# Six places for one-hot rows in the counting by source, and the edge records' writes moved to earlier stages of a four-layer graph network

## Chip, cores and metric

One core of a Trainium2 chip runs the whole kernel in one launch. The metric is the device time in microseconds (us), the median of the runs. The engines are named TensorE (PE; its weight loads PEld), Vector (DVE), Scalar (ACT), Pool (GpSimd) and SP (SyncE, which only issues DMAs here).

## What is computed

Inputs are `x` (3125 nodes x 64 features), 103,125 edges (`src`, `dst`, sorted by `dst`, self loops included), eight basis values, a type and a weight of each edge, and the weights of four layers. Each layer is added to `x` behind a layer norm and a relu:

```
h = relu(layernorm(x)); x = x + L0(h)   # two GATv2 convolutions: 4 heads x 64, gelu, then 1 x 64
h = relu(layernorm(x)); x = x + L1(h)   # e = el[src] + er[dst] + rel_w[type]; softmax over the edges
                                        #   of each dst; sum of a * h[src]
h = relu(layernorm(x)); x = x + L2(h)   # twice: h = 0.5 * h + 0.5 * segment_sum(h[src] * w, dst)
h = relu(layernorm(x)); x = x + L3(h)   # pair interaction:
p1 = tanh(p @ pp_W + pp_b)
h  = (concat(p1[src], p1[dst]) @ pi_W1 + pi_b1) @ pi_W2      # (edges, 64, 8)
i2 = tanh(sum_b(h * basis) @ ii_W + ii_b)
out = p.at[src].add(i2)                                       # added by SOURCE
```

The edges come sorted by destination, which serves layers 0 to 2. Layer 3 adds by source, so it needs its edges in another order.

## The kernel before

**Stages.** The program is a row of stages (`Stage`, line 83 on). Each has its own instruction lists for the five engines and ends in a barrier of all engines (`all_engine_barrier`, the rows of line 110). So no engine begins a stage before every engine has ended the one before. The order is: preparation and weights, `edge_slots` (the counting by source), the record loads (`rec`), two stages that build the dense matrices by cell (`edge_windows`, `dense_build`), layer 0 (node tables `tab1`, the pass over heads, node tables `tab2`, the pass `one`), layer 1 (`dense_softmax`, names `soft_`), layer 2 (`dense_gcn`, the convolution, names `gcn_`), then layer 3: `slot_p1`, the node tables `slot_uv`, `slot_pairs` and the end.

**Edge records.** The order by source is made with a table in DRAM, `edge_rows`. The 3125 nodes are cut into 98 windows of 32 source nodes (`GWINS`, `GW`), and each window has 1152 rows (`GE`). An edge's record is ten words: its destination, its place in the source window, and eight basis values. The edges lie in 825 tiles of 125 (`TILES`, `ET`). One *put* is one indirect DMA that Pool issues for one tile: 125 records of 40 bytes go to 125 rows, whose numbers stand in column `t` of `core.slot`:

```python
def put_edges(self, pool, most):                        # lines 213 to 219
    for t in self.put_order[self.put_sofar:self.put_sofar + most]:
        pool.indirect_dma_start(self.edge_rows, bass.IndirectOffsetOnAxis(ap=self.slot[:, t:t + 1], axis=0), ...
                                ).then_inc(self.put[self.put_sofar % COPIES], 16)
        self.put_sofar += 1
```

The calls of `put_edges` are spread over the program, where each takes the next `most` tiles of the list. No engine waits for a put until `slot_pairs`, whose SP waits for all of them (`wait_put`, line 3314) before its first load of `slot_rec`. The puts of before are, in order: 30 after each of the first four batches of the counting (line 3093), 0 in the record loads, 188 in `dense_build` (one or two a block, line 1885), 70 at the end of `tab1` (line 2909), 30 at the end of `tab2` (line 2921), 5 after each of 25 multiplications in the softmax (`SOFT_PUTS`, line 78; line 1985), 40 in the convolution (line 2157), 10 in `slot_p1` (line 3230), and all that are left, 242, at the end of `slot_uv` (line 3236, `TILES` as the bound).

**The counting by source** (`edge_slots`, lines 3022 to 3197) works out `core.slot`: the window's first row plus the number of earlier edges with the same source window. It takes three tiles (`J`) at a time, a *set*; there are 275 sets in five batches of 55 (`BATCH`). For set `i`:

- `heat(i)` (Vector, line 3142) compares the window numbers of 375 edges with a row of 98 numbers and writes one-hot rows, 125 x 294 in bf16, to one of the places of `hot`;
- `before(i)` (TensorE, lines 3103 to 3115: the matmuls of lines 3109 and 3112) adds the edges ahead within the set to a running sum in PSUM bank `i % 2`, and adds so much to the own window's column that it is the greatest;
- `reduce(i)` (Vector, line 3165) takes each edge's greatest column as its rank;
- `after(i)` (TensorE, lines 3117 to 3129: lines 3122 and 3125) brings the sum to the state after the whole set, takes the mark away, and counts `moved` up.

TensorE's order is before(0), before(1), after(0), before(2), after(1) and so on; Vector's is four `heat`s, then reduce(i), heat(i+4). `hot` has four places, and `heat(i)` waits for `moved`, that is for `after(i-4)`, whose place it takes. After a batch Vector turns ranks into row numbers and counts `slotted` up, and Pool, which waits for that, does its puts.

**Node tables.** `node_tables` (line 557 on) makes tables by matmul, Scalar copies and Vector subtractions, and SP stores them by thirds; its last argument `also` is what Pool does behind its fills. **Record loads** (`dense_records`): Pool fills three rows of `pad` (lines 1745 to 1747), SP stores these and the edges' types and weights as lines in DRAM, and Pool waits for ten such stores (`lined`) before its 20 gathers of line 1752. **Softmax**: per block of 125 nodes, Pool waits for Scalar's `raised`, multiplies the block's matrix (line 1983) and does its puts. **Convolution**: SP loads the matrix `dense_ew` twice, block by block (line 2152, 1562.5 KB each, six places), TensorE multiplies it by pairs of blocks (line 2173), and Pool has nothing but puts.

## Time and profile before

| | |
|---|---|
| time, median of 3 runs (lowest, highest) | 6231.18 us (6227.4, 6233.44) |
| the profiled execution's own time, its span | 6241.26 us, 6239.4 us |
| mean granted clock of TensorE | 0.824 |
| TensorE busy | 4633.2 us, 74% |
| Vector busy | 3080.1 us, 49% |
| Scalar busy | 1797.2 us, 29% |
| Pool busy | 4092.2 us, 66% |
| puts (Pool, line 216) | 825, 1014.3 us busy, 1229 ns each |

The span runs from the first to the last instruction that the profiler saw in one execution. The shares are means over stages that differ much in what they wait for, and no engine is busy all the time. Times in the rows of a timeline count from the start of the span. Puts are on Pool's line 216. A time in brackets is the engine's idle time ahead of the instruction, with what ended it; "issue" stands for time in which the engine waited for nothing that the profile shows.

### The profile page before, as it was taken

How to read it: one execution, taken by the hardware profiler on the slowest of the kernel's cores; microseconds unless marked ns; L12 is line 12 of the kernel's file. 1: busy time of each engine (PE TensorE's matmuls, PEld its weight loads, DVE VectorE, ACT ScalarE, POOL GpSimd, SP SyncE). 2: the span in 40 equal slices, each digit the busy share in tenths (PEclk: the TensorE clock that was granted, in tenths of full speed). 3: DMA queues.
4: the chain of work that ended last, by engine and by line, in shares of the span. 5: the costliest groups of instructions: out<-in, count | busy, mean ns of one | idle time of the engine just before them, and what ended most of it. 6: DMA issues, size and time to landing. Idle time of an engine off the chain costs nothing. (4 is left out here: it accounts for less than half of the span.)

```text
span 6239.4 us, 107329 instructions
## 1 busy us (share of the span) xinstructions
PE 4633.2 (74%) x41206; PEld 3107.3 (50%) x41206; DVE 3080.1 (49%) x6008; ACT 1797.2 (29%) x4764; POOL 4092.2 (66%) x3669
## 2 busy tenths in 40 slices
PE   1777499983888888747777775787830299999997
PEld 1666388862555555512222222665720266666665
DVE  3444399962666666412222223784110266666665
ACT  0000144442444444411111111121010144444443
POOL 0224299977777777667777774687067777777773
PEclk9999799977999999955555555787955699999999
DMA  3000144334555555332222222234920122212211
GB/s 82 11 2 3 35 147 146 141 105 117 138 136 138 138 138 138 84 57 52 59 57 57 58 55 48 103 116 173 376 31 4 25 58 54 56 53 55 54 53 40
DMA packets 327063, 529.55 MB, mean 85 GB/s; under 512 B 195966, under 2 KB 226748, under 8 KB 310406
## 3 DMA queue, kind: packets, MB, share of 16 engines
q0 software_dynamic: 128512, 213.37, 15.3%
q1 hardware_dynamic: 196663, 308.81, 15.3%
q8 instruction: 327, 5.36, 0.4%
q14 instruction: 175, 1.43, 0.1%
q10 hardware_dynamic: 1386, 0.58, 0.0%
HBM read 411.46 MB, written 110.39 MB: 84 GB/s over the span
## 5 line engine op out<-in xcount | busy, mean ns | idle before, releaser
L216 POOL DMA_INDIRECT edge_rows<-edge_rec,slot x825 | 1014.3, 1229 | 729.2 <-issue 362.9
L3341 POOL DMA_INDIRECT slot_far<-far_rows,slot_rec x882 | 890.6, 1010 | 353.7 <-issue 246.7
L2655 POOL DMA_INDIRECT one_src_rows<-one_rows,win_src x882 | 860.1, 975 | 296.9 <-issue 268.7
L2355 POOL DMA_INDIRECT head_src_rows<-head_rows,win_src x882 | 840.6, 953 | 276.2 <-issue 256.7
L3529 DVE TENSOR_TENSOR slot_z<-slot_ps_rep,slot_hid 128x384 f32<-128x384 f32 x1176 | 601.2, 553 | 421.6 <-PE slot_ps_rep L3384 421.6
L1899 PE MATMUL dense_ps_made<-dense_cell,dense_row 128*128 128x250 f32 x2500 | 547.8, 377 | 23.7 <-POOL dense_cell L1882 14.5
L1899 PEld LDWEIGHTS dense_ps_made<-dense_cell,dense_row 128*128 128x128 f32 x2500 | 468.0, 190 | 103.3 <-ACT dense_full L1913 35.1
L2375 PE MATMUL head_ps_m<-ident,head_src_rows 128*128 128x128 f32 x1764 | 358.8, 289 | 206.5 <-DMA head_src_rows<-head_rows,win_src 204.9
L2506 DVE TENSOR_TENSOR head_pos<-head_ps_m,head_small 128x384 f32<-128x384 f32 x588 | 300.4, 553 | 362.9 <-ACT head_small L2454 347.4
L3395 PE MATMUL slot_ps_y<-slot_z,w_z 128*64 128x192 f32 x4704 | 448.5, 333 | 0.2 <-DVE slot_z L3529 0.2
L3357 PE MATMUL slot_ps_tr<-identb,slot_hot 128*96 128x128 bf16 x882 | 139.0, 229 | 401.1 <-DVE slot_split L3520 335.2
L2674 PE MATMUL one_ps_m<-ident,one_src_rows 128*128 128x128 f32 x294 | 139.8, 475 | 362.5 <-DMA one_src_rows<-one_rows,win_src 362.5
L2375 PEld LDWEIGHTS head_ps_m<-ident,head_src_rows 128*128 128x128 f32 x1764 | 254.8, 144 | 280.1 <-DMA head_src_rows<-head_rows,win_src 252.1
L2777 DVE TENSOR_TENSOR one_pos<-one_ps_m,one_small 128x384 f32<-128x384 f32 x98 | 54.7, 558 | 641.1 <-ACT one_small L2742 634.5
L2454 ACT ACTIVATE head_small<-head_ps_m 128x384 f32<-128x384 f32 x588 | 254.6, 484 | 387.7 <-PE head_ps_m L2377 387.6
L3395 PEld LDWEIGHTS slot_ps_y<-slot_z,w_z 128*64 128x64 f32 x4704 | 312.5, 137 | 84.6 <-issue 50.9
L2377 PE MATMUL head_ps_m<-head_spread,head_xr 96*128 96x128 bf16 x1764 | 327.5, 224 | 0.0
L3357 PEld LDWEIGHTS slot_ps_tr<-identb,slot_hot 128*96 128x96 bf16 x882 | 98.2, 122 | 425.0 <-DVE slot_rest L3518 335.4
L1882 POOL TENSOR_TENSOR dense_cell<-dense_same,dense_weight 128x1250 f32<-128x1250 f32 x125 | 285.0, 2280 | 21.5 <-DVE dense_same L1858 18.3
L2021 PE MATMUL soft_ps_flat<-soft_share,soft_aug 125*65 125x125 f32 x1250 | 287.7, 406 | 0.9 <-POOL soft_share L1983 0.9
L3142 DVE TENSOR_TENSOR slots_hot<-iota_row,slots_own 125x294 bf16<-125x294 f32 x275 | 127.9, 466 | 300.6 <-PE slots_ps_run L3125 300.6
L3449 ACT COPY slot_spread<-slot_ps_tr 96x384 bf16<-96x384 bf16 x294 | 139.7, 475 | 445.0 <-PE slot_ps_tr L3358 403.0
(353 smaller groups left out, 9887.8 us busy)
## 6 DMA issues: line engine op xcount, KB each, us to landing
gcn_share<-dense_ew SPq DMA_DIRECT2D x50, 1562.5 KB, 14.6
dense_ew<-dense_full SPq DMA_DIRECT2D x25, 1562.5 KB, 5.3
dense_rel<-dense_full SPq DMA_DIRECT2D x25, 1562.5 KB, 9.4
soft_share<-dense_rel SPq DMA_DIRECT2D x25, 1562.5 KB, 6.7
head_rel_b<-win_rel SPq DMA_DIRECT2D x98, 288.0 KB
one_rel_b<-win_rel SPq DMA_DIRECT2D x98, 288.0 KB, 3.5
head_src_rows<-head_rows,win_src POOLq DMA_INDIRECT x882
one_src_rows<-one_rows,win_src POOLq DMA_INDIRECT x882
```

The source lines that it names most:

```text
L216: pool.indirect_dma_start(self.edge_rows, bass.IndirectOffsetOnAxis(ap=self.slot[:, t:t + 1], axis=0), self.edge_rec[:, t, :], None, bound ...
L1882: pool.tensor_tensor(cell[n % SLOTS][:, :, :, 1, :], same[:, n % 2, :, :, :], weight[:, c % 2, :, g * WN:(g + 1) * WN].unsqueeze(3).to_bro ...
L1899: mm = pe.matmul(made[w], row[r][:, half, w, :], cell[r][:, half, w, :, :], start=(half == 0), stop=(half == 1))
L2021: mm = pe.matmul(flat_ps[c % 2], aug[:, t, :], share[0:ET, c % RINGS, :, t], start=(t == 0), stop=(t == NT - 1))
L2355: pool.indirect_dma_start(src_rows[:, s, t, :], None, rows, bass.IndirectOffsetOnAxis(ap=core.win_src[:, w, t:t + 1], axis=0)).then_inc(ro ...
L2375: pe.matmul(to, src_rows[:, r, t, 1 + c * (P + 1):(c + 1) * (P + 1)], core.ident[:, :], start=True, stop=False, is_transpose=True)
L2377: mm = pe.matmul(to, xr[:, s, c * P:(c + 1) * P], spread[0:96, s, t * P:(t + 1) * P], start=False, stop=True)
L2506: last = v.tensor_tensor(pos[:, k % 2, c, :], m_ps[k % 2][c], small[:, k % 2, c, :], ALU.max)
L2655: pool.indirect_dma_start(src_rows[:, s, t, :], None, core.one_rows[t % GROUPS % 2], bass.IndirectOffsetOnAxis(ap=core.win_src[:, w, t:t + ...
L3341: pool.indirect_dma_start(far[:, s, t, :], None, core.far_rows, bass.IndirectOffsetOnAxis(ap=rec[:, w % RECS, t, 0:1], axis=0)).then_inc(r ...
L3395: mm = pe.matmul(y_ps[a_ * D:(a_ + 1) * D, :], core.w_z[:, c, :], of[:, a_], start=(c == 0), stop=(c == 3))
L3529: v.tensor_tensor(z[:, k % 2, r, :], rep[(4 * k + r) % 3], hid[:, k % 2, :], ALU.mult).then_inc(z_set, 1)
```

## The change

`hot` gets six places in place of four (`HOT`), and `heat(i)` waits for `after(i-6)`; Vector still runs four `heat`s ahead. The other hunks give other numbers to `put_edges`: 50 after each of the four batches, 25 in the record loads behind the three fills and ahead of the wait for `lined`, 85 in `tab1`, 45 in `tab2`, 6 after each multiplication in the softmax, 130 in the convolution. `dense_build` keeps its 188. `slot_p1` and `slot_uv` keep their calls, for which 2 and 0 are left.

```diff
--- before.py
+++ after.py
@@ -75,7 +75,7 @@
 GC = GG * P
 PAD = GE + P
 EDGE = 2 + NBASIS
-SOFT_PUTS = 5
+SOFT_PUTS = 6
 assert WINDOWS == WN * ET and NT == WN * WN and CELLS == ET
 assert TILES * ET == E and BLOCKS * BT == TILES and BLOCKS % RING == 0 and NT * ET == N and BLOCKS % ROWS == 0
 assert BT == 5 and RING * BT % COPIES == 0 and BT >= COPIES
@@ -1745,6 +1745,7 @@
                 pool.memset(pad[:, 0, :], 0).then_inc(padded, 1)
                 pool.memset(pad[:, 1, :], 1 << 20).then_inc(padded, 1)
                 pool.memset(pad[:, 2, :], 0).then_inc(padded, 1)
+                core.put_edges(pool, 25)
                 pool.wait_ge(lined, 16 * 10)
                 for f, line in enumerate(lines):
                     to = ends[:, f, :, :] if f < 2 else wide[:, f, :, :]
@@ -2154,7 +2155,7 @@
 
             @block.gpsimd
             def _(pool):
-                core.put_edges(pool, 40)
+                core.put_edges(pool, 130)
 
             @block.tensor
             def _(pe):
@@ -2906,7 +2907,7 @@
                     lambda pool, row: pool.memset(row[:, :, 0:WIDE + 3:P + 1], 1.0),
                     lambda row, part: [(node_rows(core.head_rows, (0, WIDE + 3)), row[:, :, :])]
                     + window_stores(core.gat1_win[:, :, 0:WIDE], part),
-                    lambda pool: core.put_edges(pool, 70))
+                    lambda pool: core.put_edges(pool, 85))
     with nc.sbuf_tensor("heads_t", [P, 2, NT * ET + FULL], F32) as acc:
         with nc.sbuf_tensor("heads_y", [P, GWINS, D], F32) as y:
             heads_pass(core, y)
@@ -2918,7 +2919,7 @@
                     lambda row, part: [(node_rows(core.one_rows[i], (0, D + 1)), row[:, :, i:i + D + 1])
                                        for i in range(2)]
                     + window_stores(core.gat2_win[:, :, 0:D], part),
-                    lambda pool: core.put_edges(pool, 30))
+                    lambda pool: core.put_edges(pool, 45))
     with nc.sbuf_tensor("thirds", [ET, NT, GROUPS, D + 3], F32) as got:
         thirds_pass(core, got)
         finish_thirds(core, got)
@@ -3035,6 +3036,7 @@
     SETS = TILES // J
     HALF = (SETS + 1) // 2
     BATCH = 55
+    HOT = 6
     OWN = 4096.0
     COLS = J * GWINS
     assert SETS % BATCH == 0 and TILES % J == 0
@@ -3057,7 +3059,7 @@
         rest = st.sb("rest", [ET, ET], BF16)
         back = st.sb("back", [ET, ET], BF16)
         ones = st.sb("ones", [ET, ET], BF16)
-        hot = st.sb("hot", [ET, 4, J, GWINS], BF16)
+        hot = st.sb("hot", [ET, HOT, J, GWINS], BF16)
         total = st.sb("total", [1, 2, GWINS])
         most = st.sb("most", [1, 2])
         run = [st.bank(f"run{i}")[0:ET, 0:COLS] for i in range(2)]
@@ -3090,7 +3092,7 @@
                     for i in range(b * BATCH, (b + 1) * BATCH):
                         core.put_order.extend(range(tiles_of(i).start, tiles_of(i).stop))
                     if b + 1 < SETS // BATCH:
-                        core.put_edges(pool, 30)
+                        core.put_edges(pool, 50)
 
             @block.scalar
             def _(act):
@@ -3105,7 +3107,7 @@
                     pe.wait_ge(hot_set, i + 1)
                     if i == 0:
                         pe.wait_ge(step, 8)
-                    now = hot[:, i % 4, :, :]
+                    now = hot[:, i % HOT, :, :]
                     mm = pe.matmul(run[i % 2], here[:, :], now.rearrange("p j w -> p (j w)"), start=(i < 2), stop=False,
                                    skip_group_check=True)
                     for j in range(J - 1):
@@ -3117,7 +3119,7 @@
                 def after(i):
 
                     pe.wait_ge(ranked, i + 1)
-                    now = hot[:, i % 4, :, :]
+                    now = hot[:, i % HOT, :, :]
                     for t in (rest, back):
                         pe.matmul(run[i % 2], t[:, :], now.rearrange("p j w -> p (j w)"), start=False, stop=False,
                                   skip_group_check=True)
@@ -3136,10 +3138,10 @@
             @block.vector
             def _(v):
                 def heat(i):
-                    if i >= 4:
-                        v.wait_ge(moved, i - 3)
+                    if i >= HOT:
+                        v.wait_ge(moved, i - HOT + 1)
                     shape = [ET, J, GWINS]
-                    v.tensor_tensor(hot[:, i % 4, :, :], core.iota_row[0:ET, 0:GWINS].unsqueeze(1).to_broadcast(shape),
+                    v.tensor_tensor(hot[:, i % HOT, :, :], core.iota_row[0:ET, 0:GWINS].unsqueeze(1).to_broadcast(shape),
                                     own[:, tiles_of(i)].unsqueeze(2).to_broadcast(shape), ALU.is_equal).then_inc(hot_set, 1)
 
                 v.wait_ge(src_in, 16)
```

How this moves instructions in the programs as built:

Vector in the counting, of before, at its first sets (the first four `heat`s are one row). `slots_moved` is the semaphore that `after` counts up, `slots_counted` that of `before`.

```order
L3142 TENSOR_TENSOR slots_hot<-iota_row,slots_own 125x294 x4
L3165 TENSOR_REDUCE slots_rank<-slots_ps_run 125x3 [waits slots_counted]
L3142 TENSOR_TENSOR slots_hot<-iota_row,slots_own 125x294 [waits slots_moved]
L3165 TENSOR_REDUCE slots_rank<-slots_ps_run 125x3 [waits slots_counted]
L3142 TENSOR_TENSOR slots_hot<-iota_row,slots_own 125x294 [waits slots_moved]
L3165 TENSOR_REDUCE slots_rank<-slots_ps_run 125x3 [waits slots_counted]
L3142 TENSOR_TENSOR slots_hot<-iota_row,slots_own 125x294 [waits slots_moved]
```

The same stretch of the changed kernel:

```order
L3144 TENSOR_TENSOR slots_hot<-iota_row,slots_own 125x294 x4
L3167 TENSOR_REDUCE slots_rank<-slots_ps_run 125x3 [waits slots_counted]
L3144 TENSOR_TENSOR slots_hot<-iota_row,slots_own 125x294
L3167 TENSOR_REDUCE slots_rank<-slots_ps_run 125x3 [waits slots_counted]
L3144 TENSOR_TENSOR slots_hot<-iota_row,slots_own 125x294
L3167 TENSOR_REDUCE slots_rank<-slots_ps_run 125x3 [waits slots_counted]
L3144 TENSOR_TENSOR slots_hot<-iota_row,slots_own 125x294 [waits slots_moved]
```

In the counting Pool's list stays as it is but for the runs of 30 puts, which are now 50 long. On Vector each `heat` (line 3142, now 3144) still stands right behind a `reduce`. The first two behind a `reduce` have no wait left, and each later one waits for an `after` that is two sets older than before.

Pool in the record loads, first of before:

```order
L1747 MEMSET rec_pad 1x1280
L1752 DMA rec_ends<-src_line,win_at 125x256 [waits rec_lined]
L1752 DMA rec_ends<-src_line,win_at 125x256 x4
L1752 DMA rec_ends<-dst_line,win_at 125x256 x5
L1752 DMA rec_wide<-ew_line,win_at 125x256 x5
L1752 DMA rec_wide<-rel_line,win_at 125x256 x5
```

The changed kernel there:

```order
L1747 MEMSET rec_pad 1x1280
L216 DMA edge_rows<-edge_rec,slot 112896x10 x25
L1753 DMA rec_ends<-src_line,win_at 125x256 [waits rec_lined]
L1753 DMA rec_ends<-src_line,win_at 125x256 x4
L1753 DMA rec_ends<-dst_line,win_at 125x256 x5
L1753 DMA rec_wide<-ew_line,win_at 125x256 x5
L1753 DMA rec_wide<-rel_line,win_at 125x256 x5
```

25 puts now stand between the last fill and the wait for the stores, ahead of every gather of the stage.

Pool from the start of the convolution to the end of the `slot_uv` tables, first of before; `x2` on the barrier's row counts two such rows:

```order
L2155 UNCONDITIONAL_BRANCH
L216 DMA edge_rows<-edge_rec,slot 112896x10 x40
L2144 UNCONDITIONAL_BRANCH
L110 ISA [waits barrier_Pool_Activation_PE_DVE_SP_gather] x2
L3228 UNCONDITIONAL_BRANCH
L216 DMA edge_rows<-edge_rec,slot 112896x10 x10
L3210 UNCONDITIONAL_BRANCH
L110 ISA [waits barrier_Pool_Activation_PE_DVE_SP_gather]
L616 UNCONDITIONAL_BRANCH
L621 MEMSET slot_uv_part 125x3x128
L216 DMA edge_rows<-edge_rec,slot 112896x10 x242
L571 UNCONDITIONAL_BRANCH
```

The changed kernel there:

```order
L2156 UNCONDITIONAL_BRANCH
L216 DMA edge_rows<-edge_rec,slot 112896x10 x130
L2145 UNCONDITIONAL_BRANCH
L110 ISA [waits barrier_Pool_Activation_PE_DVE_SP_gather] x2
L3230 UNCONDITIONAL_BRANCH
L216 DMA edge_rows<-edge_rec,slot 112896x10 x2
L3212 UNCONDITIONAL_BRANCH
L110 ISA [waits barrier_Pool_Activation_PE_DVE_SP_gather]
L616 UNCONDITIONAL_BRANCH
L621 MEMSET slot_uv_part 125x3x128
L571 UNCONDITIONAL_BRANCH
```

Apart from the barriers and the tables' fill nothing else stands on Pool's queue there. The 40 puts of the convolution become 130. Of the ten in `slot_p1` two are left, and behind the last fill of `slot_uv` there is none.

## Rows read from the trace of the kernel before

**Rows 1.** groups by line, engine Pool, 4700 to 4900 and 244 to 290 (xcount | busy, mean ns | idle)
```profile
L216 POOL DMA_INDIRECT edge_rows<-edge_rec,slot x133 | 160.8, 1209 | 40.5 <-issue 40.5
...
L216 POOL DMA_INDIRECT edge_rows<-edge_rec,slot x30 | 37.5, 1250 | 129.1 <-issue 129.1
```

**Rows 2.** windows: us, busy of PE, PEld, DVE, ACT, POOL, then PEclk, DMA share, GB/s
```profile
4644.00:4646.00 2.00, 0.00 (x0) 0.00 (x0) 0.00 (x0) 0.00 (x0) 1.69 (x2) 0.50 0.13 6
4350.00:4360.00 10.00, 7.61 (x108) 7.29 (x106) 0.74 (x4) 0.26 (x1) 7.92 (x7) 0.83 1.01 385
4390.00:4400.00 10.00, 8.37 (x153) 8.04 (x150) 0.74 (x4) 0.27 (x1) 0.00 (x0) 1.00 1.00 424
```

**Rows 3.** timeline, end of `slot_uv`: start us, us, engine, line [idle before <-releaser]
```profile
4924.13 1.21 POOL L216 DMA_INDIRECT edge_rows<-edge_rec,slot  x1 [0.30 <-issue]
...
4928.91 0.35 SPq L3318 DMA_DIRECT2D slot_rec<-edge_rows  x1
```

**Rows 4.** all instructions of line 3142: durations in ns, and what they waited for
```profile
L3142 DVE TENSOR_TENSOR slots_hot<-iota_row,slots_own x275: 459/466/469, 133.0 to 667.7; 125x294 bf16<-125x294 f32 x138
...
  PE slots_ps_run L3125: 300.6, 271
```

**Rows 5.** timeline, a set in the counting and the last sets
```profile
301.10 0.47 DVE L3142 TENSOR_TENSOR slots_hot<-iota_row,slots_own 125x294 bf16<-125x294 f32 x1 [1.11 <-PE slots_ps_run L3125]
...
301.48 0.46 DVE L3165 TENSOR_REDUCE slots_rank<-slots_ps_run 125x3 f32<-125x294 f32 x1
...
302.29 0.45 PE L3122 MATMUL slots_ps_run<-slots_hot,slots_back 125*125 125x294 bf16 x1
...
302.54 0.47 PE L3125 MATMUL slots_ps_run<-slots_hot,slots_ones 125*125 125x98 bf16 x2
...
303.05 0.47 DVE L3142 TENSOR_TENSOR slots_hot<-iota_row,slots_own 125x294 bf16<-125x294 f32 x1 [1.11 <-PE slots_ps_run L3125]
...
670.45 0.29 PE L3109 MATMUL slots_ps_run<-slots_hot,slots_here 125*125 125x294 bf16 x1
...
670.58 0.29 PE L3112 MATMUL slots_ps_run<-slots_hot,slots_ones 125*125 125x196 bf16 x2
```

**Rows 6.** timeline, Pool's first put
```profile
244.18 1.23 POOL L216 DMA_INDIRECT edge_rows<-edge_rec,slot  x1 [120.30 <-issue]
```

**Rows 7.** page part 2, granted clock of TensorE in 40 slices of the span
```profile
PEclk9999799977999999955555555787955699999999
```

**Rows 8.** timeline of Pool where the next stages begin
```profile
676.26 1.16 POOL L1745 MEMSET rec_pad<- 1x1280 int32 x1 [60.07 <-POOLq L3598]
...
694.44 1.24 POOL L1752 DMA_INDIRECT rec_ends<-src_line,win_at  x1 [14.82 <-DMA rel_line<-rec_nat]
...
1479.55 0.99 POOL L2355 DMA_INDIRECT head_src_rows<-head_rows,win_src  x1 [7.61 <-POOLq L110]
...
2695.98 0.99 POOL L2655 DMA_INDIRECT one_src_rows<-one_rows,win_src  x1 [28.22 <-POOLq L110]
```

**Rows 9.** timeline, Pool's first multiplication in the softmax
```profile
3937.59 6.78 POOL L1983 TENSOR_TENSOR soft_share<-soft_share,soft_term 125x3125 f32<-125x3125 f32 x1 [42.73 <-ACT soft_term L2050]
```

**Rows 10.** what the 25 instructions of line 1983 waited for
```profile
  ACT soft_term L2050: 50.0, 18
```

**Rows 11.** timeline, the convolution: its first load, a pair's matmuls, the next stage
```profile
4309.15 2.84 SPq L2152 DMA_DIRECT2D gcn_share<-dense_ew  x5
...
4395.31 5.59 PE L2173 MATMUL gcn_ps_flat<-gcn_share,h 125*64 125x125 f32 x100 [1.63 <-issue]
...
4522.03 1.82 DVE L512 TENSOR_REDUCE norm_mean<-x 125x25 f32<-125x1600 f32 x1 [1.05 <-PEq L110]
```

**Rows 12.** timeline, the stage ahead of `slot_uv`
```profile
4548.91 0.93 ACT L3224 ACTIVATE slot_p<-slot_p_ps_p,b_pp 64x500 f32<-64x500 f32 x2 [0.99 <-PE slot_p_ps_p L3217]
...
4558.24 0.42 POOL L621 MEMSET slot_uv_part<- 125x384 bf16 x1 [2.79 <-POOLq L110]
```

**Rows 13.** page part 6: engine, KB each, median us from issue to landing
```profile
gcn_share<-dense_ew SPq DMA_DIRECT2D x50, 1562.5 KB, 14.6
```

## The prediction

> **What bounds the kernel now.** Times of the trace are in us from the start of the span. I read the page first: its chain of waits names only the last two vector instructions, so it explains nothing here, and the kernel has to be read stage by stage, since every stage ends at a barrier of all engines and is as long as its longest engine. I looked for what each stage waits for, and above all for stretches in which one engine works alone.
>
> The longest one is the tail of the tables for the pair pass (`slot_uv`). It gives Pool all puts that are still to be done, 242 of them. A put (one indirect DMA of 125 edge records) takes 1.209 us and 0.30 us of issue after it, 1.51 us in all when nothing else runs [rows 1]. The tables' own stores have landed by about 4645, where the moved bytes fall to 6 GB/s [rows 2], yet Pool's last put begins at 4924.13 and the next stage only at 4928.91 [rows 3]. The reader is to see 281 us in which nothing but Pool works.
>
> The second is the counting by source (`edge_slots`), 133 to 674. Vector has two operations for a set, `heat` (0.466 us) and `reduce` (0.46 us), but it sat idle 300.6 us over 271 sets ahead of `heat`, always for TensorE's `after` [rows 4]. One set takes 1.95 us (301.10 to 303.05), 1.11 of them that wait [rows 5]. With four places, `heat(i+4)` waits for `after(i)`, which itself has just waited for `reduce(i)`: a circle of after, heat and reduce. Pool is not in it: it starts its puts at 244.18 [rows 6], does 30 in 46 us, and stands until the next batch of 55 sets, 107 us long, is ready.
>
> **The change, part by part.** 250 puts leave the end (242 from `slot_uv`, 8 from the stage ahead of it): 80 go to the counting, 25 to the record loads, 15 each to the two table stages, 25 to the softmax, 90 to the convolution. Each goes onto Pool's queue ahead of whatever Pool does next there, so each stage is asked how much idle Pool had at its end.
>
> *Counting.* With six places `heat(i+4)` waits for `after(i-2)`, which lies ahead of `before(i)` on TensorE, and `reduce(i)` has already waited for that; so the wait is always met and 1.11 us a set go. Next late is TensorE or Vector. TensorE has 5 x 294 columns a set. The page's row of the granted clock reads 9 there, full speed [rows 7], but the rows show 294 columns every 0.25 us (302.29 to 302.54), which is the pace of 1.2 GHz; at the very end, where no `heat` is left and TensorE runs without a gap, it is 0.13 us (670.45 to 670.58), the pace of 2.4 GHz [rows 5]. At the low pace a set takes 1.25 us without a gap, at the high one 0.67 us. Then Vector bounds: `heat` to `reduce` starts are 0.38 us apart [rows 5], two such make 0.76 us, two whole durations 0.93 us. I take 0.85, since TensorE without gaps is just the state in which the last rows went fast.
> The first batch took 133.0 to 244.18, that is 55 x 1.95 + 4; it becomes 55 x 0.85 + 4 = 51, so Pool's first put comes at 184. A batch of 50 puts is 50 x 1.55 (1.250 + 0.30 beside `heat`, [rows 1]) = 78 us, more than the 48 us of a batch: Pool now bounds the stage. 200 puts, the last ones at the quiet price, take 307, to 491, and 3 us for the barrier make 494, where the next stage now starts at 676.26 [rows 8]. **-182 us.** With the low pace the first batch is 73 us and the gain 160; with 0.76 us a set it is 187. The 80 added puts cost nothing only because of the puts that become the bound themselves: without them this term would be larger by up to 116.
>
> *Record loads.* Pool ends its fills at 679.6 and waits 14.82 us for a store before its first gather at 694.44, and all of the stage waits for the gathers [rows 8]. 25 puts are 37.9 us; 14.8 are covered, the rest, with one issue gap, is not: **+23.5**.
>
> *Tables.* In the first, Pool is idle 7.61 us before the next stage's first gather [rows 8]. In `slot_uv` the next stage began 3.6 us after Pool's end [rows 3], so 4.0 of these are slack and 15 x 1.514 - 4.0 = **+18.7** is paid. In the second Pool is idle 28.22 us [rows 8], slack 24.6 against 22.7: **0**.
>
> *Softmax.* Pool multiplies (the first takes 6.78 us) and then puts 5 times, 25 blocks long; it waited for `raised` only 50.0 us in 18 places, 42.73 of them before the first block [rows 9, 10]. So in 24 periods Pool had 7.3 us of slack. 24 x 1.514 - 7.3 = **+29.0**; the last six puts lie beside the last matmuls.
>
> *Convolution.* The stage's first load is issued at 4309.15, and the next stage begins at 4522.03 [rows 11]. DMA is full all the while (1.01, 1.00), and with puts the core moves 385 GB/s, without them 424 [rows 2]. 130 puts are 197 us, inside the 212. But over 90 x 1.514 = 136 us the loads now have the lower rate, (385 - 4)/424, 4 being what the puts move themselves (5 KB each 1.5 us): 136 x 0.10 = **+14**. Its 40 puts before went at full pace beside full DMA (7 in 10 us, [rows 2]).
>
> *Before and in `slot_uv`.* Ahead of it, Pool's ten puts end at 4555.4 while ScalarE is done at 4549.84 [rows 12]; two puts remain: **-6**. In `slot_uv` none remains; it then ends with its stores at about 4645 and the barrier at 4647.5 in place of 4928.9: **-281**.
>
> Sum: -182 + 23.5 + 18.7 + 0 + 29.0 + 14 - 6 - 281 = -383.8. The profiled execution took 6241.26 us (span 6239.4), so it would be 5857.5. The three runs' median is 6231.18, 10 less; I set the same saving against it: **5847 us**.
>
> Bounds of what no row shows: a set between 0.76 us (-5) and 1.25 us (+22); Pool's exit between 2.1 and 3.6 us, +-1 at three stages; the convolution between 0 (puts in DMA time otherwise lost) and twice the loss (+14); the softmax between +25 and +38 (if no slack is taken up).
>
> **A rule against it.** In this stage `heat` ran beside 120 puts, and its 275 instructions lie between 459 and 469 ns [rows 4], so none was held up by a put; a put beside them was 0.04 us longer than a quiet one [rows 1]. The sum takes that 0.04. The Trainium skill (SBUF — State Buffer, Who interferes with whom) says that a DVE instruction with two SBUF inputs, as `heat` is, contends with a GpSimd instruction that reads SBUF, and that the second to come is blocked for the whole of the first. By that rule, with `heat` now twice as dense, the sum would be the rival below, not this one; the trace does not agree with the full block.
>
> **The rivals.**
> (a) TensorE stays at 1.2 GHz while counting. For it: it did so for 270 sets; against: it was never without a gap before the end. +22: 5869 us.
> (b) Puts and `heat` hold each other up. Where each holds the other once, a put gains up to 0.466 and a set up to 1.25 us; at a period of 1.5 us a batch is 86.5 us, more than Pool's 78, the stage ends at 133 + 5 x 86.5 + 3 = 568 and the gain is 108: 5847 + 74 = 5921 us; a half of it is 5884. Against: [rows 4].
> (c) The wait goes but another takes its place and the set stays at 1.95 us (PSUM has two banks, and the chain before, reduce, after is still there). Then this stage gains nothing: 5847 + 182 = 6029 us. Against: without `heat` in the circle the last sets show TensorE going on at once.
> (d) TensorE drops to 1.2 GHz in the convolution because its gaps grow there: the matmuls of a pair of blocks take 5.59 us at the full clock [rows 11], and at half of it 11.2, more than the 8.3 us in which DMA at 381 GB/s brings the pair's 3.2 MB. At the 13 pairs that the added puts reach this is +38: 5885 us. Against: beside the first 40 puts the granted clock was 0.83 and more, and the rate that of DMA [rows 2].
> (e) Slower: in the convolution the puts queue behind the full DMA, and Pool has to wait for each to land before the next is issued. A load there takes 14.6 us to land [rows 13]; 130 x 14.6 = 1898 us in place of 212, +1686 on the rest, 7533 us. It decides from (212 + 384)/130 = 4.6 us a put. The 40 puts of before at 1.5 us each in the same traffic speak against it.
>
> **The numbers.** The forecast 0.66, (a) 0.12, (b) 0.08, (c) 0.04, (d) 0.08, (e) 0.01, and 0.01 that moves cancel to nothing. 0.2% is about what a measurement can tell from no change. All but (e) and the last are faster by more. The range 5812 to 5905 holds the forecast with its bounds, (a), (d) and half of (b); (c), the worst of (b) and (e) are left out.
>
> **What would show it.** In the profile after: no wait ahead of `heat`; sets 0.8 to 0.95 us apart and 294 columns every 0.13 us; Pool's puts in the counting without a break from about 184 to 491 and the other engines idle from about 380; the first record gather 38 us after Pool's fills; softmax blocks some 1.2 us further apart; the convolution 226 us long with Pool done before its end; nothing alone on Pool before the pair pass. It is wrong if sets stay above 1.4 us, if a put costs above 1.6 us anywhere, or if the stages not touched change.

## The result and the profile after

The changed kernel took **5839.92 us** (median, 5839.04 to 5843.02) against 6232.31 for the kernel before (6227.4 to 6239.28): a ratio of 0.9371, 95% interval 0.9354 to 0.9387. The forecast was 5847 us in a range of 5812 to 5905. The profiled execution's span went from 6239.4 to 5841.1 us, 398 less.

The page after, its busy times and the granted clock in 40 slices:

```profile
span 5841.1 us, 107329 instructions
PE 4431.9 (76%) x41206; PEld 2970.7 (51%) x41206; DVE 3089.2 (53%) x6008; ACT 1797.8 (31%) x4764; POOL 4094.0 (70%) x3669
...
PEclk9975999958999999955555555588796999999999
...
L216 POOL DMA_INDIRECT edge_rows<-edge_rec,slot x825 | 1013.6, 1229 | 354.8 <-issue 242.0
```

Pool makes the same 825 puts in the same 1014 us of busy time; its idle time ahead of them fell from 729.2 us to 354.8, and 251 of these 374 us are the counting's, where Pool waited 306 us for the batches before and now waits 55, for the first one. Busy times hardly move, but for TensorE's, which fall by 200 us.

First the counting. These are rows of the timeline of Vector and of TensorE in it (start, length, operation):

```profile
250.44 0.45 DVE L3144 TENSOR_TENSOR slots_hot<-iota_row,slots_own 125x294 bf16<-125x294 f32 x1
250.82 0.45 DVE L3167 TENSOR_REDUCE slots_rank<-slots_ps_run 125x3 f32<-125x294 f32 x1
251.19 0.48 DVE L3144 TENSOR_TENSOR slots_hot<-iota_row,slots_own 125x294 bf16<-125x294 f32 x1
...
250.75 0.29 PE L3124 MATMUL slots_ps_run<-slots_hot,slots_back 125*125 125x294 bf16 x1
250.88 0.31 PE L3127 MATMUL slots_ps_run<-slots_hot,slots_ones 125*125 125x98 bf16 x2
```

To be compared with [rows 5]: no wait stands in brackets any more, `heat` follows `heat` after 0.75 us in place of 1.95, and TensorE does 294 columns in 0.13 us in place of 0.25. The prediction called these the paces of 2.4 and of 1.2 GHz. But the granted clock did not change between them, as one window of before and one of the changed kernel show (the third number from the end):

```profile
400.00:440.00 40.00, 30.76 (x144) 25.15 (x143) 17.53 (x42) 0.00 (x0) 0.00 (x0) 1.00 0.00 1
300.00:340.00 40.00, 38.48 (x357) 35.87 (x355) 39.82 (x109) 0.00 (x0) 32.06 (x27) 1.00 0.10 6
```

So that the matmuls went twice as fast once they had no gaps is shown, and that it was the clock is not. Over the whole stage, from the list of all `heat`s (durations in ns, first and last start):

```profile
L3144 DVE TENSOR_TENSOR slots_hot<-iota_row,slots_own x275: 447/454/489, 132.8 to 347.1; 125x294 bf16<-125x294 f32 x138
```

Pool's timeline at the two ends of its puts there:

```profile
179.11 1.46 POOL L216 DMA_INDIRECT edge_rows<-edge_rec,slot  x1 [55.18 <-DMA edge_rows<-slots_blank]
...
482.50 1.22 POOL L216 DMA_INDIRECT edge_rows<-edge_rec,slot  x1 [0.30 <-issue]
488.23 1.16 POOL L1745 MEMSET rec_pad<- 1x1280 int32 x1 [4.51 <-POOLq L3600]
```

The 275 `heat`s lie between 132.8 and 347.1, and the list names nothing that Vector waited for. Pool's first put starts at 179.11 (before, at 244.18 [rows 6]), its last one of the 200 at 482.50, and the next stage at 488.23 (before, at 676.26 [rows 8]). So for 131 us, from 352 on, Pool works almost alone, as the windows view shows:

```profile
352.00:485.00 133.00, 0.00 (x0) 0.00 (x0) 0.84 (x5) 0.00 (x0) 105.47 (x87) 0.50 0.09 4
```

Second, the other end. SP's queue at the end of `slot_uv` in the changed kernel:

```profile
4521.73 3.24 SPq L635 DMA_DIRECT2D near_win<-slot_uv_part  x1
4531.08 0.35 SPq L3320 DMA_DIRECT2D slot_rec<-edge_rows  x1
```

The pair pass now begins 6 us behind the last store's issue; before, it began some 284 us after the bytes had stopped, by about 4645 [rows 2, 3].

The length of every stage whose length changed, from the first row of a stage to the first of the next (differences of starts in the two timelines), beside the forecast. The heads pass is listed too, though no put moved there:

| stage | before | after | change | forecast |
|---|---|---|---|---|
| counting (from 123.60) | 552.66 | 364.63 | -188.0 | -182 |
| record loads | 68.58 | 92.01 | +23.4 | +23.5 |
| first norm and tables | 137.24 | 155.72 | +18.5 | +18.7 |
| heads pass with its end | 1142.63 | 1140.48 | -2.2 | 0 |
| second tables | 73.77 | 75.83 | +2.1 | 0 |
| softmax | 403.86 | 434.88 | +31.0 | +29.0 |
| convolution | 212.83 | 226.87 | +14.0 | +14 |
| last norm, `slot_p1` | 36.21 | 28.42 | -7.8 | -6 |
| `slot_uv` | 370.57 | 81.23 | -289.3 | -281 |
| all others | 3241.05 | 3241.03 | 0.0 | 0 |

The heads pass takes between 1123.7 and 1129.0 us in the eleven traces of this case, whatever is changed, so its -2.2 is scatter. The +2.1 of the second tables is not: they take 73.6 and 73.8 us in the two traces with 30 puts there and 75.1 to 76.8 in the seven with 45. Of the other stages none moved by more than 1.2 us (`dense_build`, 581.0 to 582.2).

### The profile page after: what moved, and what is told of

The parts are those of the page before. It is cut to its first block and busy times, and to the rows that moved or that the text cites. A ratio compares the mean times of both kernels' runs of the same rounds, so it can differ in the third digit from the quotient of the medians.

```text
span 5841.1 us, 107329 instructions
## 1 busy us (share of the span) xinstructions
PE 4431.9 (76%) x41206; PEld 2970.7 (51%) x41206; DVE 3089.2 (53%) x6008; ACT 1797.8 (31%) x4764; POOL 4094.0 (70%) x3669
## 3 DMA queue, kind: packets, MB, share of 16 engines
q14 instruction: 175, 1.43, 0.1%
## 5 line engine op out<-in xcount | busy, mean ns | idle before, releaser
L216 POOL DMA_INDIRECT edge_rows<-edge_rec,slot x825 | 1013.6, 1229 | 354.8 <-issue 242.0
L3343 POOL DMA_INDIRECT slot_far<-far_rows,slot_rec x882 | 894.8, 1014 | 426.6 <-issue 246.7
L1912 ACT COPY dense_full<-dense_ps_made 128x125 f32<-128x125 f32 x625 | 173.9, 278 | 321.2 <-PE dense_ps_made L1900 321.2
L2675 PEld LDWEIGHTS one_ps_m<-ident,one_src_rows 128*128 128x128 f32 x294 | 53.8, 183 | 418.7 <-DMA one_src_rows<-one_rows,win_src 395.6
L2389 PE MATMUL head_ps_e<-head_pos,att_wide 128*64 128x384 f32 x1176 | 260.0, 521 | 0.0
L2022 PEld LDWEIGHTS soft_ps_flat<-soft_share,soft_aug 125*65 125x65 f32 x1250 | 217.3, 176 | 63.3 <-POOL soft_share L1984 2.3
```

The costliest lines, as they stand in the source:

```text
L2022: mm = pe.matmul(flat_ps[c % 2], aug[:, t, :], share[0:ET, c % RINGS, :, t], start=(t == 0), stop=(t == NT - 1))
L3343: pool.indirect_dma_start(far[:, s, t, :], None, core.far_rows, bass.IndirectOffsetOnAxis(ap=rec[:, w % RECS, t, 0:1], axis=0)).then_inc(r ...
```

## The experiments

In all of them the time is compared with the kernel before, run on the same chip (medians 6235.4 to 6237.4 us in the three sets of runs).

**Six places alone.** All puts as in the kernel before:

```diff
+    HOT = 6
-        hot = st.sb("hot", [ET, 4, J, GWINS], BF16)
+        hot = st.sb("hot", [ET, HOT, J, GWINS], BF16)
-                    if i >= 4:
-                        v.wait_ge(moved, i - 3)
+                    if i >= HOT:
+                        v.wait_ge(moved, i - HOT + 1)
...
                         core.put_edges(pool, 30)
```

> Six places alone, every put as in the kernel before. Theory (a stage is as long as its longest engine; the places take the wait away, and then Vector needs 0.78 us a set as in the changed kernel's trace): four batches of 30 puts are 46 us each beside batches of 43 us, so Vector ends at about 352, Pool at about 354, and the next stage's fills start at about 358 in place of 676.26: -318 us, 5914 us, with Pool's tail of 242 puts as long as before. Rival (the 188 us that the counting lost in the changed kernel are all that six places can give, because Vector or TensorE holds the stage at 488): 6232 - 188 = 6044 us.

Measured 5925.15 us, ratio 0.9501 (0.9485 to 0.9517), 311 less. Pool's last put of the stage and the next stage's first fill, from Pool's timeline of this run:

```profile
359.46 1.20 POOL L216 DMA_INDIRECT edge_rows<-edge_rec,slot  x1 [0.30 <-issue]
364.66 1.15 POOL L1745 MEMSET rec_pad<- 1x1280 int32 x1 [3.99 <-POOLq L3599]
```

The places are worth 311 us here, not 188: with 30 puts a batch Vector (to 351) and Pool (to 360.7) end nearly together. The stage ended 7 us later than expected, and these are a slip in the expectation: its own terms, a first batch of 43 us from 133 on and four batches of puts of 46 us, make 360 for Pool's end and not 354. Pool's 120 puts ran from 179.25 without a break, and the exit took 4.0 us. (The other 4 us of the 11 between 5914 and 5925 are the kernel before, 6236 in this set of runs and 6232 in the sum.)

**The puts moved, four places.** One number of the changed kernel:

```diff
-    HOT = 6
+    HOT = 4
```

> The changed kernel with four places: only the numbers of puts are changed. Theory: with sets 1.95 us apart a batch takes 107 us and 50 puts 76, so the 80 added puts cost nothing in the counting, which ends at 676 as before; all other stages are as in the changed kernel. 5840 + 188 = 6028 us. Rival (puts beside heat lengthen the circle of after, heat and reduce): each of the 80 puts adds up to 0.47 us to a set, 6065 us; the places between Pool's puts and the sets would then be seen in longer sets.

Measured 6032.47 us, ratio 0.9675 (0.9659 to 0.9691). The counting took 553.6 us, as before, with 80 more puts in it. This is the list of the `heat`s, with what they waited for:

```profile
L3144 DVE TENSOR_TENSOR slots_hot<-iota_row,slots_own x275: 451/466/468, 132.8 to 667.2; 125x294 bf16<-125x294 f32 x138
its engine sat idle before it (us, times) until:
  PE slots_ps_run L3127: 300.3, 271
```

The wait of [rows 4] (300.6 us, 271 times) is there again within 0.3 us, so the 80 more puts had no part in it. The two parts of the change give 311 and 204 us alone but 392 together: 123 us are lost between them, the price of the 80 puts (80 x 1.52 = 122) that are free in the counting only as long as the sets are slow.

**Five places.** `HOT = 5` in the changed kernel.

> Five places in place of six. Theory: heat(i+4) then waits for after(i-1), which stands on TensorE right behind before(i), and reduce(i) takes about as long as that after does; a wait of at most 0.2 us a set is left, sets are 0.78 to 0.95 us apart, the first put is at 179 to 187, and since Pool bounds the stage the time is 5840 to 5848 us. Rival (the circle comes back with a lower step and TensorE falls to the pace of 1.2 GHz): sets of 1.2 us or more, first put at about 203, 5864 us.

Measured 5844.23 us (two runs). All `heat`s together waited 2.0 us, and the first put started at 180.83: the circle is gone with the fifth place. The time is 4 us above that of six places, and the counting took 367.4 us in place of 364.6; with two runs and one trace I don't count that as an effect of the sixth place.

**Thirty puts a batch again.** In the changed kernel; of the 80 left over 8 fall to `slot_p1` and 72 to `slot_uv`.

```diff
-                        core.put_edges(pool, 50)
+                        core.put_edges(pool, 30)
```

> The changed kernel with 30 puts a batch in the counting again; the 80 left over fall to slot_uv. Theory: the 80 puts were the bound of the counting, 1.52 us each; it ends at about 356 in place of 488 (-132). In slot_uv 80 puts are 121 us beside a stage that lasts 81 from its fill, so with the end of the stage +44. 5840 - 132 + 44 = 5752 us. Rival (puts in the counting are hidden beside Vector and TensorE, as the change means them to be): the counting is as long as before this edit and only the +44 is seen, 5884 us.

Measured 5761.69 us, ratio 0.9237 (0.9221 to 0.9252): 1.3% under the change's time. The counting took 243.0 us in place of 364.6 (-122), `slot_uv` 114.0 in place of 81.2 (+33) and the stage ahead of it, with ten puts in place of two, 35.8 in place of 28.4 (+7). The 80 puts that the change added to the counting were its bound. The expectation has the slip of the first run again: it let the stage end at 356, and it ended at 365.5.

**The puts of the record loads in parts.**

```diff
-                core.put_edges(pool, 25)
+                core.put_edges(pool, 9)
                 pool.wait_ge(lined, 16 * 10)
...
                                                 ).then_inc(got, 16)
+                core.put_edges(pool, 12)
```

> The changed kernel with the 25 puts of the record loads in three parts: 9 ahead of the wait for the stores (13.6 us in the 14.8 that Pool waited there before), 12 behind the last gather (18.2 us in the 21 until the next stage), and 4 left over to slot_uv, which has 80 us for them. Theory (a put costs only where it pushes something that is waited for): the stage goes back from 92.0 to about 68.6 us, 5840 - 23 = 5817 us. Rival (21 puts in this stage cost their 1.5 us each wherever they stand, because the stage ends with Pool's list or the stores suffer from them): 5840 - 6 = 5834 us or more.

Measured 5818.63 us, ratio 0.933 (0.9315 to 0.9346). The stage took 69.8 us in place of 92.0, with 21 puts in it in place of 25. So the cost is in the place on the queue, and hardly in the puts: 21 of them cost 1.2 us there (68.6 us without any).

**Five puts a block in the softmax.** `SOFT_PUTS = 5` in the changed kernel.

> The changed kernel with five puts a block in the softmax; the 25 left over fall to slot_uv, where 38 us are covered. Theory (Pool bounds the softmax from the fifth put on, and slot_uv has cover): the softmax goes from 434.9 to 403.9 us, nothing is added, 5840 - 31 = 5809 us. Rival (slot_uv has no cover, as its stores and Pool's puts hold each other up): 5809 + 5 to 5809 + 38, up to 5847 us.

Measured 5821.21 us, ratio 0.9334 (0.9319 to 0.935). The softmax took 403.2 us in place of 434.9 and `slot_uv` 82.6 in place of 81.2, as the theory has it; but the stage ahead of that took 36.1 in place of 28.4 us, since `slot_p1` does ten puts as soon as ten are left. I had overlooked that call; its 7.6 us explain the 12 us of the miss for the most part.

**No puts in the convolution.** `put_edges(pool, 0)` in place of 130.

> The changed kernel without puts in the convolution; the 130 fall to slot_uv. Theory (beside puts the loads have 383 in place of 424 GB/s, a tenth less, and nothing else): the convolution takes 212.8 - 40 x 0.156 = 206.6 us in place of 226.9 (-20); slot_uv becomes 1 + 197 + 4 us in place of 81 (+121). 5840 - 20 + 121 = 5941 us. Rival (the 14 us came from TensorE's lower clock or from the order of loads and matmuls): the convolution stays at 213 to 227 us, 5947 to 5961 us, and the moved bytes stay under 400 GB/s without puts.

Measured 5937.29 us. The convolution took 206.2 us (206.6 expected), and a window in it reads

```profile
4300.00:4320.00 20.00, 18.68 (x307) 17.86 (x307) 2.35 (x12) 0.79 (x3) 0.00 (x0) 1.00 1.00 420
```

420 GB/s. The same view of the changed kernel, with puts:

```profile
4254.00:4274.00 20.00, 14.41 (x217) 13.40 (x213) 2.23 (x12) 0.79 (x3) 16.03 (x14) 0.91 1.01 383
```

383 GB/s at a DMA share of 1.01, of which the puts move some 3. Over 130 x 1.514 = 197 us the loads so lose a tenth of 423 GB/s, 20 us, and 20.6 were measured, 0.16 us a put: the loss of rate beside puts is the price. The granted clock of 0.91 there is not the cause, for without puts too there are windows of 20 us at 0.88 and 0.92, and they have 423 and 425 GB/s.

**Puts where Pool was idle ahead of a barrier.** The changed kernel's trace has some 240 us in which Pool waits at a barrier or for another engine: 30.5 ahead of the first tables, 31.7 ahead of the second, 68.6 ahead of the softmax, 43.4 ahead of its first multiplication, 18.5 ahead of the convolution, 47.5 ahead of `slot_p1`. The edit adds calls of `put_edges` there, as these two, and behind the last gathers of four stages, and lowers the numbers elsewhere:

```diff
-def normalise(core, tag, h_t):
+def normalise(core, tag, h_t, puts=0):
...
+            if puts:
+                @block.gpsimd
+                def _(pool):
+                    core.put_edges(pool, puts)
...
                 pool.tensor_copy(aug[:, :, 0:D], core.h[:, :, :]).then_inc(aug_set, 1)
+                core.put_edges(pool, 25)
                 for c in range(NT):
```

> Six places, and the puts where Pool was seen idle before a barrier: 28 a batch in the counting, 9 + 12 in the record loads, 6 in the edge windows, 9 at the end of the heads pass and 18 of the next one, 9, 9, 5 and 9 in the layer norms, 8 in the stage behind the one-head pass, 25 ahead of the softmax's first multiplication and 4 (for 6) behind each, 74 and 43 in the table stages, 140 in the convolution, 3 and the last 46 in the pair tables. Theory (puts in idle time of Pool are free): counting -130, records -23, first tables -18, second -2, softmax -31 and up to -30 more, convolution +1: 5840 - 204 = 5636 us, down to 5606. Rival (puts beside norms, gathers' ends and stores slow these by what they take themselves): 121 puts stand in such places, 1.5 us each, +184 on it, 5820 us.

Measured 5663.53 us, ratio 0.9083 (0.9068 to 0.9099). The theory holds in the main and is 28 us too hopeful: taking the fifth put from the softmax gave nothing (403.8 us with four puts a block, 403.2 with five in the run above), the four norms grew by 1.9 to 2.4 us each, the stage behind the one-head pass by 2.8 and `slot_uv` by 4.8. In one norm the reason shows in the timeline of Vector and Pool:

```profile
3989.21 1.83 DVE L516 TENSOR_TENSOR h<-x,norm_mean 125x1600 f32<-125x1600 f32 x1
3989.47 2.65 POOL L216 DMA_INDIRECT edge_rows<-edge_rec,slot  x1 [0.30 <-issue]
...
3995.61 1.83 DVE L526 TENSOR_TENSOR h<-h,norm_rstd 125x1600 f32<-125x1600 f32 x1
3995.80 3.03 POOL L216 DMA_INDIRECT edge_rows<-edge_rec,slot  x1 [0.31 <-issue]
3997.47 0.99 DVE L528 TENSOR_SCALAR h<-h 125x1600 f32<-125x1600 f32 x1
4001.12 0.18 DVE L2211 TENSOR_SCALAR gcn_half<-has_edges 125x25 f32<-125x25 f32 x1 [2.66 <-PEq L110]
```

Two things are to be seen. The put that started at 3989.47 under a two-operand f32 instruction of Vector took 2.65 us and the one at 3995.80 took 3.03, in place of 1.21; Vector's instructions keep their 1.83 us. And the next stage started 2.3 us after Pool's last put and 2.7 after Vector's end, where the same stage of the changed kernel, with no put in it, started 0.75 us after Vector's end.

**The same, spread anew.** By that trace: five puts in the softmax, two fewer in each small stage, 43 left for `slot_uv`.

> The version before with the puts spread by what its trace showed. There the softmax took 403.8 us with four puts a block and 403.2 with five in another run, so the fifth is free: five. In the norms, the stage behind the one-head pass, the record loads and both table stages the stage had grown by 1.2 to 5 us, since Pool's last put ended within 3 us of the stage's end or after it: two puts fewer in each (norms 7, 7, 3 and 7, that stage 5, record loads 8 + 11, tables 72 and 42, slot_p1 2), 20 ahead of the softmax's first multiplication, and what is left, 43, in slot_uv. Theory (a put costs when Pool leaves the stage as the last, not because it stands in that stage): the four norms and the small stage go back to 12.1, 17.9 and 17.3 us, the tables lose 4 to 5 us each, in all -17: 5663 - 17 = 5646 us. The puts beside Vector's long f32 instructions stay stretched to 1.5 to 3 us, as they were. Rival (the growth came from Pool and Vector holding each other up, for each put that lies beside a Vector instruction): the norms stay above 13 and 19 us with the fewer puts, and the time is 5655 to 5663 us.

Measured 5649.04 us (5644.15 to 5654.11), ratio **0.9057** (0.9045 to 0.907), the fastest of all and 3.3% under the change. The norm ahead of the convolution, now with three puts:

```profile
3986.80 1.83 DVE L516 TENSOR_TENSOR h<-x,norm_mean 125x1600 f32<-125x1600 f32 x1
3987.09 2.63 POOL L216 DMA_INDIRECT edge_rows<-edge_rec,slot  x1 [0.30 <-issue]
...
3996.80 0.18 DVE L2211 TENSOR_SCALAR gcn_half<-has_edges 125x25 f32<-125x25 f32 x1 [0.74 <-PEq L110]
```

The put under Vector's instruction is as long as it was (2.63), but the norm is back at 12.06 us from 13.98, and the stage behind the one-head pass at 17.25 from 20.09. So the stages had grown by Pool's late exit, and not by the puts as such. `slot_uv` did not come back (85.3 us with 43 puts, 86.0 with 46). The traces tell where its 4 us lie: from the fill to the end of its last store's issue it takes 79.3 us beside 43 puts and 75.2 without any, and in both the next stage begins 6.0 us later. So its stores are slower beside puts, as the loads of the convolution are.

## Why the prediction was right, point by point

**The reading of the bound** held: a stage is as long as its longest engine, Pool was alone for 281 us at the end, and Vector waited in a circle in the counting. Each part alone and both together gave what their stage's longest engine says. Two terms that were put at nothing or left out were not nothing, and are small: stores beside puts (the second tables and `slot_uv`, below).

**The counting** was to lose 182 us and lost 188. The first put came at 179.11, not at 184, as a set took 0.78 us and not the 0.85 that I chose between 0.76 and 0.93; a put cost 1.52 beside `heat`, not 1.55; the exit took 4.5 us, not 3. That TensorE would do 294 columns in 0.13 us once the gaps are gone is what the rows show; that this is its clock they do not show, since the granted clock reads 1.00 at either pace. (A batch of 55 sets at 0.85 is 46.8 us and not the 48 of the text; the sum doesn't use it.) The sentence that the 80 puts "cost nothing only because of the puts that become the bound themselves" stands, but its "up to 116" was 7 short: 123 were measured. This is the weakest point of the change.

**The record loads, the first tables and the convolution** came within 0.3 us of their terms, each by the same working: Pool's idle time at that place against puts at 1.514 us, or the rate beside puts against the rate without.

**The second tables** were put at 0, since 15 puts fit in Pool's 24.6 us of slack, and cost 2.1. Pool's last put there ends 6.6 us before the next stage begins, so its exit is not what holds the stage; the last store's issue ends 67.3 us behind the stage's start in place of 65.8, and the next stage begins 8.5 us after it in place of 8.0. The working had asked Pool alone and not the stores beside its puts. That the total still fits owes something to luck: the heads pass, where nothing was changed, was 2.2 us shorter in this trace.

**The softmax** was mis-sized by 2: 31.0 in place of 29.0. From the first to the last multiplication a block took 14.08 us before (3937.6 to 4275.6 over 24) and 15.35 after (3792.5 to 4160.9), 24 x 1.27 = 30.5. So the added puts took up 24 x 1.514 - 30.5 = 5.8 us of slack and not the 7.3 that Pool had waited. With four puts a block was no shorter: there Pool waited in all 25 blocks, 49.4 us in all, for Scalar's `soft_term`, and so is not the bound.

**The tail** was mis-sized by 10, the largest error: -297 in place of -287. `slot_p1` gave 7.8 and not 6. In `slot_uv` I had ended the stores where the bytes had stopped in the trace of before, but these stores had run beside puts: from the fill to the end of the last store's issue they took 80.2 us then and 75.2 now, and 75.2 again in other runs without puts there. And the exit behind them took 3 us less than I had put.

**The total.** The errors are -6 us for the counting, +2 for the softmax, +2 for the second tables, -10 for the tail and -2 of scatter in the heads pass. They leave 14 us between the two profiled executions (398 saved, 384 forecast). That the forecast of 5847 lies only 7 above the measured 5840 is luck in part: the errors cancel in part, and the medians differ by 392 where the profiled executions differ by 398.

**The rivals.** (a) and (d), TensorE at half its pace, did not come: with no wait the counting ran at 0.13 us for 294 columns, and in the convolution a granted clock of 0.84 to 1.00 behind the first 20 us was enough for DMA's pace. (c), another wait in the place of the removed one, fell with the list of `heat`s, which waits for nothing ("PSUM has two banks" there is to say that the running sum of this kernel uses two). (e) fell with 14 puts in each 20 us of the convolution until the 130 were issued. (b), puts and `heat`s that hold each other up, is true in one direction, and the trace of before had shown it. Of its 120 puts in the counting, 24 began while a `heat` ran, and these took 1.43 us on average; the 24 that began under a `reduce` and the 72 with Vector idle took 1.21. The 0.04 us of the prediction is the mean over the puts of a batch, and hides 0.22 us for each put that was hit. Two puts of before, one that begins under a `heat` and one that begins just ahead of a `heat`:

```profile
256.30 0.47 DVE L3142 TENSOR_TENSOR slots_hot<-iota_row,slots_own 125x294 bf16<-125x294 f32 x1 [1.11 <-PE slots_ps_run L3125]
256.41 1.43 POOL L216 DMA_INDIRECT edge_rows<-edge_rec,slot  x1 [0.30 <-issue]
...
258.14 1.21 POOL L216 DMA_INDIRECT edge_rows<-edge_rec,slot  x1 [0.30 <-issue]
258.24 0.47 DVE L3142 TENSOR_TENSOR slots_hot<-iota_row,slots_own 125x294 bf16<-125x294 f32 x1 [1.11 <-PE slots_ps_run L3125]
```

The first put begins when its `heat` has 0.36 us left and is 0.22 us longer than the second. So it goes in all rows: the 24 puts of before are longer than 1.21 us by what was left of the `heat` less 0.13 us (0.20 left, 0.07 longer; 0.41 left, 0.28 longer), and so are the 40 that began under a `heat` in the run with four places. The norm's puts of 2.65 and 1.55 us fit too (1.57 left, 1.44 longer; 0.47 left, 0.34 longer); the one of 3.03 us is longer than that by 0.3. In the other direction there is next to nothing: the `heat`s of before stay within 459 to 469 ns, and of the changed kernel's the 78 that start within the first 0.1 us of a put take 476 ns on average, against 454 for the 63 that start with no put running. This agrees with the rule of the Trainium skill (SBUF — State Buffer, Who interferes with whom), which calls the pair of ports that Vector and GpSimd share an exclusive lock, as far as Pool is the one that comes second. The prediction's "the trace does not agree with the full block" is right for `heat` and wrong for the put.

In the changed kernel the hold hardly costs anything, since few puts meet it: of the 114 that began up to 352, at most nine did so under a `heat`, and 98 under a `reduce` alone, so that the mean was 1.22 us. The put's period of 1.52 us is about twice the set's 0.76; a put that is held ends later and so moves the next ones out from under the `heat`s. That this is what keeps them in step I only suppose.

By its own signs the prediction was off in one: a put was to cost no more than 1.6 us anywhere, and the first one took 1.46 and 18 in the first tables 1.43, with 0.30 of issue each. Averaged over a stage every put stays under 1.6.

## What to carry to other kernels

Take a wait out of one engine's circle and work that was free beside it becomes the bound: price both parts together, and put the filler where an engine is idle ahead of a barrier, not at a fixed share. Where stages end in barriers, filler on Pool is free only until some 2 to 4 us before the stage's other engines end (an estimate: 2.3 to 4.5 us of exit behind Pool less the 0.75 behind Vector), and it costs its full length ahead of anything that others wait for. Where DMA is what ends the stage, it costs a little even inside the slack: 0.16 us a put in the convolution, 4 to 5 us in all in `slot_uv`. Ask of each queue what stands behind the added work.

## What the runs showed that I had not expected

- The store that clears `edge_rows` is nearly what the first put waits for. It is issued at 124.65 and lands 53.5 us later, at 178.2, and the first batch of row numbers is ready at 177.95. The first put starts 1.08 to 1.09 us behind the row numbers in the kernel before and in eight of the other traces; in the changed kernel it is 1.16, in the run without puts in the convolution 1.29, and in these two the put's row names the store. So the store held Pool up by 0.1 to 0.2 us. By these times faster sets would start Pool earlier by 1 us at most; this I worked out and did not test.
- A put that begins under a Vector instruction with two operands in SBUF is stretched, by up to 1.8 us (3.03 against 1.21); one that begins under Vector's reductions or under those with an operand in PSUM is not (1.22 in the softmax, beside instructions of 3.4 us). In the first tables 18 puts that began under line 613, whose operands are both in SBUF, took 1.43 us on average.
- Leaving a stage costs more when Pool is last: 2.3 us from the end of its last put to the next stage's first row in the norm, 2.9 in the first tables, 3.5 to 4.5 after the counting, against 0.75 after Vector.
